# Cross attention: maxima rows joined to the queries in PSUM, and head sums copied two units at a time

**Trace summary.** The page is one execution under the profiler, slowest core; times in us unless marked ns, Lnnn a source line. Parts: engine busy times, 40 slices in busy tenths (PEclk is TensorE's granted clock), DMA queues, the critical chain, the costliest instruction groups (busy, mean ns, idle before and its releaser), DMA issues. The chain is left out here.

```text
span 1271.0 us, 33084 instructions
## 1 busy us (share of the span) xinstructions
PE 1056.1 (83%) x12028; PEld 576.7 (45%) x12028; DVE 1006.1 (79%) x2587; ACT 872.6 (69%) x1764; POOL 403.7 (32%) x832
## 2 busy tenths in 40 slices
PE   5799996589999999999999899986688779339993
PEld 2344443234444444444444444443344445328883
DVE  7478875588989889898898989974599968766664
ACT  3488883178888888888888898894287855315553
POOL 3211112305050240512305041020623316546662
PEclk8699998689999999999999999998699999659997
DMA  6971004623123232231323203100660013201113
GB/s 166 216 154 38 3 2 110 150 76 72 61 61 102 62 81 63 73 86 51 90 67 86 69 16 100 38 2 22 158 127 2 2 47 104 83 13 43 47 47 116
DMA packets 76648, 92.32 MB, mean 73 GB/s; under 512 B 8463, under 2 KB 62711, under 8 KB 76488
## 3 DMA queue, kind: packets, MB, share of 16 engines
q1 hardware_dynamic: 72392, 83.90, 26.0%
q0 software_dynamic: 2496, 5.12, 1.5%
q10 hardware_dynamic: 1600, 1.18, 0.4%
HBM read 64.37 MB, written 27.02 MB: 72 GB/s over the span
## 5 line engine op out<-in xcount | busy, mean ns | idle before, releaser
L1473 DVE TENSOR_REDUCE MG<-bank 128x1 f32<-128x512 f32 x768 | 481.5, 681 | 54.9 <-PE bank L1242 52.4
L1390 ACT ACTIVATE PT<-bank 128x512 f32<-128x512 f32 (+1 forms) x624 | 335.1, 598 | 45.8 <-PE bank L1272 42.4
L1272 PE MATMUL bank<-QP,KP 54*128 54x256 bf16 (+1 forms) x1664 | 264.1, 274 | 32.2 <-ACT PT L1390 14.3
L1242 PE MATMUL bank<-KP,QP 54*128 54x512 bf16 (+1 forms) x1024 | 267.1, 342 | 10.3 <-DMA KP<-ctx_k_parts 9.7
L1292 PE MATMUL bank<-PT,VP 128*9 128x256 f32 (+1 forms) x2688 | 196.9, 366 | 0.8 <-ACT XT L1390 0.8
L1272 PEld LDWEIGHTS bank<-QP,KP 54*128 54x128 bf16 (+1 forms) x1664 | 93.5, 95 | 194.6 <-ACT PT L1390 92.1
L1554 POOL TENSOR_TENSOR MP<-MN,ZERO 128x4 bf16<-128x4 f32 x128 | 26.6, 208 | 414.4 <-DVE MN L1486 409.4
L1390 ACT ACTIVATE XT<-bank 128x512 f32<-128x512 f32 (+1 forms) x208 | 116.3, 599 | 18.4 <-PE bank L1272 16.7
L896 PE MATMUL bank<-QP,KP 51*128 51x256 bf16 x512 | 95.8, 281 | 33.5 <-ACT QP L827 8.7
L863 PE MATMUL bank<-KP,QP 51*128 51x256 bf16 x512 | 98.3, 289 | 3.9 <-DVE MG L988 1.2
L1292 PEld LDWEIGHTS bank<-PT,VP 128*9 128x9 f32 (+1 forms) x2688 | 76.0, 90 | 55.3 <-issue 20.6
(11 more groups left out here) (282 smaller groups left out, 1995.0 us busy)
## 6 DMA issues: line engine op xcount, KB each, us to landing
KP<-ctx_k_parts SPq DMA_DIRECT2D x128, 100.1 KB
ctx_k_parts<-KPARTS SPq DMA_DIRECT2D x16, 600.4 KB, 5.3
KP<-ctx_k_parts SPq DMA_DIRECT2D x128, 59.4 KB
CN<-in_ctx SPq DMA_DIRECT2D x8, 768.0 KB
RAW<-in_w_gate_up SPq DMA_DIRECT2D x8, 512.0 KB, 3.8
QP<-q_parts SPq DMA_DIRECT2D x20, 192.0 KB
ctx_k_parts<-KPARTS SPq DMA_DIRECT2D x16, 200.1 KB, 5.6
UQ<-bias_table SPq DMA_DIRECT2D x4, 768.0 KB, 8.6
```

What stands on the lines that cost most here:

```text
L1242: return nc.tensor.matmul(out, k.QP[half, p, b * S + 128 * qt:b * S + 128 * (qt + 1)], k.KP[half, p, a:a + w], start=True, stop=True)
L1272: return nc.tensor.matmul(bank[0:rows[t], S * at:S * (at + 1)], k.KP[half, p, 128 * t:128 * t + rows[t]], k.QP[half, p, b * S:(b + 1) * S] ...
L1390: nc.scalar.activation(PT[n % NP][0:rows[t], :], bank_of("s", g, t)[0:rows[t], :], ACT.Exp).then_inc(exp_done, 1)
L1473: nc.vector.tensor_reduce(MG[:, g % 4, 2 * s + qt, chunk:chunk + 1], bank[:, :], AX.X, ALU.max).then_inc(m_read, 1)
```

**Starting point.**

- median of 3 runs: 1277.24 us
- the profiled execution: 1272.84 us
- its span: 1271.0 us
- PE busy: 1056.1 us, 83%
- DVE busy: 1006.1 us, 79%
- ACT busy: 872.6 us, 69%
- POOL busy: 403.7 us, 32%
- from 230 to 860 us, most of the cross attention: PE, DVE, ACT busy of 630: 570.84, 546.69, 512.35 us

**Reference program.**

```python
q = _split_heads(x @ qw + qb)
k = _split_heads(ctx @ kw + kb)
v = _split_heads(ctx @ vw + vb)
scores = jnp.einsum('bqhd,bkhd->bhqk', q, k) / np.sqrt(D // H).astype(np.float32)
if mask is not None:
    scores = scores + mask
probs = jax.nn.softmax(scores, axis=-1)
out = jnp.einsum('bhqk,bkhd->bqhd', probs, v)
```

**Change tried.** The turned maxima are no longer copied into QP. TensorE writes a unit's queries into a PSUM bank (QP by the identity, 128x256), adds the turned maxima to it with two more matmuls, and one copy of 128x256 takes both to a new tile QM, from which the score tiles read. MP becomes 128 columns wide, with zeros where no maximum stands, and is cleared once. The rows of QP that were unused are set to zero by two DMAs at the start. PO uses both halves of its bank, so that two units' sums leave in one copy of 128x512 after every second unit.

```diff
@@ -577,8 +577,11 @@
+        for s in range(2):
+            spare = slice(HALF * s + CROSS_ROWS, HALF * (s + 1))
+            sp.dma_start(k.QP[spare, :, :].bitcast(F32), zeros(k, [HALF - CROSS_ROWS, PAIRS])).then_inc(self.last_in, 16)
         sp.wait_ge(self.mask_placed, 16 * 2 * B)
-        sp.wait_ge(self.last_in, 32)
+        sp.wait_ge(self.last_in, 64)
@@ -1165,7 +1168,8 @@
-        MP = k.sb("MP", [128, 4, 4, 3], BF16, stack=st)
+        MP = k.sb("MP", [128, 4, QT, 128], BF16, stack=st)
+        QM = k.sb("QM", [128, 2, S], BF16, stack=st)
@@ -1270,7 +1275,7 @@
-                                        k.QP[half, p, b * S:(b + 1) * S], start=True, stop=True)
+                                        QM[half, g % 2, :], start=True, stop=True)
@@ -1278,9 +1283,10 @@
+                at_q = S * (g % 2)
                 if i == 0:
-                    if g > 0:
-                        pe.wait_ge(o_read, g)
+                    if g >= 2 and g % 2 == 0:
+                        pe.wait_ge(o_read, g // 2)
@@ -1289,23 +1295,25 @@
-                            last = nc.tensor.matmul(k.PO[32 * c:32 * c + HD + 1, q:q + w],
+                            last = nc.tensor.matmul(k.PO[32 * c:32 * c + HD + 1, at_q + q:at_q + q + w],
...
             def max_rows(g, i):
+                b, p = batch_of(g)
+                out = take_bank("m", g, i)
+                nc.tensor.matmul(out[:, 0:S], k.IDB[:, :], k.QP[:, p, b * S:(b + 1) * S], start=True, stop=False,
+                                 skip_group_check=True)
                 pe.wait_ge(max_split, 4 * (g + 1))
-                out = take_bank("m", g, i)[:, :].bitcast(BF16)
-                for j in range(4):
-                    r = HALF * (j // 2)
-                    last = nc.tensor.transpose(out[r:r + 3, 128 * (j % 2):128 * (j % 2 + 1)], MP[:, g % 4, j, :],
-                                               k.IDB[:, :])
+                for qt in range(QT):
+                    last = nc.tensor.matmul(out[:, 128 * qt:128 * (qt + 1)], MP[:, g % 4, qt, :], k.IDB[:, :],
+                                            start=False, stop=(qt == QT - 1), skip_group_check=True)
                 last.then_inc(m_turned, 1)
 
             def batch_sums(b, i):
-                pe.wait_ge(o_read, PAIRS * (b + 1))
+                pe.wait_ge(o_read, PAIRS // 2 * (b + 1))
@@ -1391,19 +1399,17 @@
             def place_maxima(g, i):
-                b, p = batch_of(g)
                 act.wait_ge(m_turned, g + 1)
-                for s in range(2):
-                    half_m = slice(HALF * s, HALF * s + 3)
-                    last = nc.scalar.copy(k.QP[half_m, p, b * S:(b + 1) * S],
-                                          bank_of("m", g, i)[:, :].bitcast(BF16)[half_m, 0:S])
-                last.then_inc(m_rows, 1)
+                nc.scalar.copy(QM[:, g % 2, :], bank_of("m", g, i)[:, 0:S]).then_inc(m_rows, 1)
 
             def read_sums(g, i):
+                if g % 2 == 0:
+                    return
                 act.wait_ge(pv_done, NV * (g + 1))
                 if g >= NO:
                     act.wait_ge(sums_turned, (g - NO) // PAIRS + 1)
-                nc.scalar.copy(OT[:, g % NO, :], k.PO[:, 0:S]).then_inc(o_read, 1)
+                nc.scalar.copy(OT[:, (g - 1) % NO:(g - 1) % NO + 2, :],
+                               k.PO[:, :].rearrange("p (j n) -> p j n", j=2)).then_inc(o_read, 1)
@@ -1557,7 +1563,8 @@
-                x, parts = MN[:, g % 4, :], [MP[:, g % 4, :, a] for a in range(3)]
+                x = MN[:, g % 4, :].rearrange("p (s q) -> p s q", s=2)
+                parts = [MP[:, g % 4, :, :].rearrange("p q (s c) -> p s q c", s=2)[:, :, :, a] for a in range(3)]
@@ -1594,6 +1601,7 @@
+            nc.gpsimd.memset(MP[:, :, :, :].bitcast(F32), 0.0).then_inc(parts_cleared, 1)
```

More of the change, by code:

```diff
@@ L1185, in phase_cross @@
         vp_set, zero_made, psum_cleared = sem("vp_set"), sem("zero_made"), sem("psum_cleared")
+        parts_cleared = sem("parts_cleared")
         ctx_in, ctx_turned, ctx_t_taken = sem("ctx_in"), sem("ctx_turned"), sem("ctx_t_taken")
@@ L1604, in _ @@
             split_queries(3)
+            pl.wait_ge(parts_cleared, 1)
             cross_steps({"split": split_maxima, "K": split_keys})
```

**Outcome.** Slower: a run takes 1.1% more time than it did.

The changed kernel took 1292.1 us (median of 9 runs, 1288.51 to 1297.79) beside 1277.56 us for the kernel before: a ratio of 1.0112, 95% interval 1.0095 to 1.013. It is 14.5 us slower.

What follows compares the result with a forecast made beforehand. Cross attention was taken as held by three engines in one fixed order, none idle for long. Minus 6, plus 6, plus 2, plus 1 gave 3 us slower; leaning to the gain, 1278 us was likeliest, range 1261 to 1291 us.

Steps and rivals of the forecast that it cites:

- Its one gain, 6 us: ScalarE's shorter copying of maxima and sums: 0.1 us a unit returned where ScalarE is last to be ready, minus 6 us.
- TensorE's part of the join: 512 full-width columns replace four narrow transposes: 0.12 us a unit where TensorE is last, say 48 units, plus 6 us.
- the longer copy of the sums: ScalarE's larger copy of the sums delays each batch's first step by 0.2 us, eight times: plus 2 us.
- The 1 us for clearing MP and the spare rows: Clearing MP and the spare rows of QP may cost 1 us.
- The rival that was named: TensorE's exponential waits end by ScalarE queued behind these copies; half of 0.42 us a unit returns, 13 us less; faster by over 0.5%: 0.34.

**Why the prediction was wrong.**

The forecast was 1278 us, no change, in a range of 1261 to 1291 us; the time was 1292.1 us. Its one gain, 6 us, does not exist, and two of its costs were too small: 6 us for TensorE's part of the join, where it was 9 us, and 2 us for the longer copy of the sums, where it was 6.4 us. (Its terms add up to 3 us slower, about 1280 us; the 1278 us leaned towards the gain without a term for it. To slower by over 0.5%, which came, it gave the least chance, 0.27.)

**Main cause.** The change took about 0.42 us of work a unit from ScalarE where ScalarE was waiting anyway, and put 0.14 us on TensorE in each of 64 units and 0.2 us on ScalarE in each of the 32 places where TensorE does wait for it: 64 x 0.14 + 32 x 0.2 = 15.4 us, beside 14.1 us found between the traces of the two kernels. (A unit is the step from one negation of the maxima on VectorE to the next; from the first negation of the 64 to the last it was 597.97 us before and 612.11 us after.) With the join of maxima and queries alone the kernel was 0.72% slower, with the paired copy of the sums alone 0.60%, with both 1.12%.

**The gain that was counted, 6 us from ScalarE's relief: none.** The prediction read rightly that ScalarE waits 0.44 us for TensorE's next scores behind the two copies of the maxima, and still counted 0.1 us a unit as returned. It wanted this only for units in which ScalarE is the last to be ready, but 6 us needs some 60 of the 64. With one of the two copies left out of the kernel before, the time was the same (ratio 0.9993, interval 0.9979 to 1.0007) and the median length of each of a batch's eight units stayed within 0.01 us. ScalarE's timeline of the changed kernel shows the same:

```profile
621.39 0.37 ACT L1403 CAST QM<-bank 128x256 bf16<-128x256 f32 x1
622.69 0.60 ACT L1398 ACTIVATE XT<-bank 128x512 f32<-128x512 f32 x1 [0.93 <-PE bank L1277]
```

The wait behind the copy of the maxima has grown from 0.44 to 0.93 us: by the 0.37 us by which the copying became shorter (0.74 us for the two copies, 0.37 us for the one), and by the 0.12 us or so that TensorE now takes longer. The other half of the relief, a copy of the sums left out after every even unit, gave nothing either, as shown below.

**TensorE's cost of the join: the size per unit about right (0.12 us forecast, 0.14 us measured), the number of units wrong (48 forecast, all 64 measured).** That is 9 us, not 6 (8.0 us from the first negation to the last with the join alone). TensorE's timeline around the turning of the maxima, in a unit of the kernel before and then in the same unit after:

```profile
612.93 0.28 PE L1272 MATMUL bank<-QP,KP 54*128 54x256 bf16 x1
...
614.07 0.23 PE L1303 MATMUL bank<-IDB,MP 128*3 128x128 bf16 x2 [0.52 <-DVE VP L1504]
614.09 0.40 PE L1292 MATMUL bank<-PT,VP 128*9 128x256 f32 x2
614.12 0.23 PE L1303 MATMUL bank<-IDB,MP 128*3 128x128 bf16 x2
...
615.14 0.28 PE L1272 MATMUL bank<-QP,KP 54*128 54x256 bf16 x1
```

```profile
619.92 0.28 PE L1277 MATMUL bank<-QM,KP 54*128 54x256 bf16 x1
...
620.96 0.28 PE L1307 MATMUL bank<-QP,IDB 128*128 128x256 bf16 x1 [0.43 <-DVE VP L1510]
621.08 0.28 PE L1311 MATMUL bank<-IDB,MP 128*128 128x128 bf16 x2
621.28 1.05 PE L1298 MATMUL bank<-PT,VP 128*9 128x256 f32 x16
622.27 0.28 PE L1277 MATMUL bank<-QM,KP 54*128 54x256 bf16 x1
```

Before, the four products with 3 output rows and the first products with the values (9 output rows each) start within 0.05 us of one another: the narrow work goes beside the rest. After, the values start 0.32 us behind the first product of the join. From that first product to the next scores it is 1.31 us, not 1.07; from the scores ahead of it to those behind, 2.35 us, not 2.21, since the join begins 0.10 us sooner after those scores. So 0.24 us of added TensorE time show as 0.14 us. The join starts sooner after the product ahead of it in each of the eight units of a batch (by 0.08 to 0.10 us), and by as much with the identity product left out, so that product is not the reason: it comes with turning the maxima by full-width products in place of narrow transposes. Which of these two differences does it no run isolates. What the narrow ones had cost can be estimated from the same lines: from the first product with the values to the next scores it is 0.99 us after (622.27 - 621.28), and 1.07 us before from the first of the four narrow products, so about 0.08 us for the four. The added cost is then 0.32 - 0.10 - 0.08 = 0.14 us. That TensorE's columns are the cause is shown by the changed kernel without the identity product, 256 full-width columns less: each unit was 0.10 to 0.11 us shorter. The Trainium skill, "TensorE: Matmul & The Clock Gate", section "Why this matters for your kernels", states that products with few output rows run concurrently when each lands in a column group of its own; the starts at 614.07, 614.09 and 614.12 us agree.

The step that failed here is the number of units in which TensorE is last. The prediction said 48, without saying which or why; six units of eight, those with preparation of the next batch, would make 48. The other two grew by 0.14 us like the rest with the join alone (8.20 to 8.34 us for the last). VectorE is busy for nearly all of that last unit, but it has one wait for a grain of TensorE, and this wait carries the whole cost. VectorE's timeline before, then after:

```profile
412.13 0.69 DVE L1473 TENSOR_REDUCE MG<-bank 128x1 f32<-128x512 f32 x1 [0.18 <-PE bank L1242]
```

```profile
414.31 0.69 DVE L1479 TENSOR_REDUCE MG<-bank 128x1 f32<-128x512 f32 x1 [0.32 <-PE bank L1247]
```

The wait grew from 0.18 to 0.32 us, in seven batches of seven within 0.01 us; without the identity product it was 0.20 us.

**The paired copy of the sums: 2 us forecast, 32 x 0.2 = 6.4 us by the unit lengths.** (It was 7.9 us from the first negation to the last with that copy alone; in that trace TensorE also waited 2.8 us more for the DMA of the keys.) The longer copy was counted only where the next step needs the sums, once a batch. It stands at the end of each odd unit, 32 times, though, ahead of exponentials that TensorE needs in every unit. ScalarE and then TensorE after an odd unit of the changed kernel:

```profile
615.84 0.59 ACT L1411 COPY OT<-bank 128x512 f32<-128x512 f32 x1 [0.21 <-PE bank L1298]
616.32 0.60 ACT L1398 ACTIVATE XT<-bank 128x512 f32<-128x512 f32 x1
```

```profile
615.70 0.28 PE L1277 MATMUL bank<-QM,KP 54*128 54x256 bf16 x1
...
616.98 0.28 PE L1277 MATMUL bank<-QM,KP 54*128 54x256 bf16 x1 [0.45 <-ACT XT L1398]
```

and the same place of the kernel before, where the copy is 128x256, ScalarE and then TensorE:

```profile
609.05 0.37 ACT L1406 COPY OT<-bank 128x256 f32<-128x256 f32 x1 [0.21 <-PE bank L1292]
609.34 0.60 ACT L1390 ACTIVATE XT<-bank 128x512 f32<-128x512 f32 x1
```

```profile
608.91 0.28 PE L1272 MATMUL bank<-QP,KP 54*128 54x256 bf16 x1
...
609.99 0.28 PE L1272 MATMUL bank<-QP,KP 54*128 54x256 bf16 x1 [0.25 <-ACT XT L1390]
```

The exponential begins 0.62 us after TensorE's scores instead of 0.43 us, and TensorE's next scores come 1.28 us after the last instead of 1.08. Both are about the 0.21 us by which the copy is longer (586 against 373 ns). At the end of an even unit the kernel before has its short copy too, and the changed kernel none. First the kernel before, ScalarE and then TensorE:

```profile
619.45 0.37 ACT L1406 COPY OT<-bank 128x256 f32<-128x256 f32 x1 [0.37 <-PE bank L1292]
619.74 1.09 ACT L1390 ACTIVATE PT<-bank 128x512 f32<-128x512 f32 x2
```

```profile
619.32 0.28 PE L1272 MATMUL bank<-QP,KP 54*128 54x256 bf16 x1
...
620.39 0.28 PE L1272 MATMUL bank<-QP,KP 54*128 54x256 bf16 x1 [0.25 <-ACT PT L1390]
```

and the changed kernel, ScalarE and then TensorE:

```profile
626.87 1.09 ACT L1398 ACTIVATE PT<-bank 128x512 f32<-128x512 f32 x2 [0.66 <-PE bank L1277]
```

```profile
626.44 0.28 PE L1277 MATMUL bank<-QM,KP 54*128 54x256 bf16 x1
...
627.52 0.28 PE L1277 MATMUL bank<-QM,KP 54*128 54x256 bf16 x1 [0.25 <-ACT PT L1398]
```

The exponential begins 0.42 us after the scores before and 0.43 us after them now, and TensorE's step is 1.07 and 1.08 us. The short copy had just fitted into the time between TensorE's last product with the values and the first scores' arrival; leaving it out moves nothing, making it longer costs all that it grows. With the paired scheme, but a copy of only 256 columns after every second unit, the time was that of the kernel before (ratio 1.0005, interval 0.9985 to 1.0024), so the second half of the bank and the skipped copies have no cost or gain that the interval shows. The Trainium skill, "ScalarE: Activation LUTs", section "What ACT_TABLE_LOAD costs", gives an ACTIVATE on this engine a fixed part and 0.833 ns for each element of a row; an estimate from that page for 256 elements more is 213 ns, and the trace of the copies agrees with 586 - 373 = 213 ns.

**The 1 us for clearing MP and the spare rows: not resolved.** The clearing of MP took 0.52 us on GpSimd. The first negation came at 252.6 us in the changed kernel, but at 257.5 and 258.4 us in the two other traces with the clearing and the spare rows, and at 253.1 to 254.7 us in the four traces without them, so a cost of more than 1 us there is not excluded. Nor is it explained why the stretch from the last negation to the end, which the change leaves nearly alone, was 419.4 us in the profiled run before and 423.1 us after; it was 419.4 to 425.3 us over the seven traces, and 424.3 us with the paired sums alone.

**The rival that was named**, 13 us faster by way of ScalarE's queue, rested on the waits of TensorE for exponentials. Such waits exist (0.25 us at 620.39 us above), but the exponential on which this one ends began 0.42 us after its scores, and no sooner (0.43 us) where the copy ahead of it was gone: the scores set its start. That no such wait hangs on the copies of the maxima is shown by the kernel that leaves one of them out.

**What to carry to other kernels.**

Taking work off an engine is worth only what it holds up: look at what stands behind the shortened instruction. If its engine then waits for another, the saving becomes a longer wait. Merging two copies into a long one is not neutral even when the total falls: the short copy may have fitted into a gap, and the long one sticks out of it where other engines need what comes next. And on TensorE count by width as well as by columns: four narrow products that ran beside others cost about 0.08 us here (an estimate), and the full-width ones that do the same work 0.32 us, of which 0.10 us came back by their earlier start.

**What the runs showed of the hardware.**

Narrow products did not start beside the full-width ones ahead of them: 512 columns of full width delayed the products with the values by 0.32 us and 256 columns by 0.21 to 0.22 us, where four narrow products of 128 columns let them start within 0.02 us. The step from full width to narrow seems to cost about 0.09 us by itself (an estimate): in the kernel before, the products with the values start at 610.32 us, 0.21 us behind a score product of 256 columns, where such products follow each other at 0.12 us. Not expected was how exactly a stage with four busy engines repeats itself: with one of the maxima copies left out, each of the eight median unit lengths came back within 0.01 us of the kernel before, so that a cost of 0.02 to 0.04 us a unit can be read from a single trace though it would be at most 2.6 us, a fifth of one per cent, in the time. The exception is the seventh unit of a batch, in which TensorE first needs the next batch's keys and in some batches waits for their DMA: its length ranged from 8.5 to 9.9 us over the seven traces.
